# Sums over heads in a recurrence: full-width matmuls batch by batch, or four 32-column strips for two batches at a time

### Which function is being tuned?

```python
x = x + 0.5 * ffn(layernorm(x))          # shared and routed experts
def step(S, inp):                        # S: [batch, head, i, j]
    r_t, k_t, v_t = inp
    kv = k_t[..., :, None] * v_t[..., None, :]
    o = einsum('bhi,bhij->bhj', r_t, S + u[None, :, :, None] * kv)
    S = w[None, :, :, None] * S + kv
    return (S, o)
o = scan(step, 0, (r, k, v))
y = (o * g) @ Wo.T
x = x + layernorm_of(y) * ln_w + ln_b
x = x + 0.5 * ffn(layernorm(x))
```

### What does the change do?

The sums of two batches are now issued together, as one group of four matmuls. Each has 32 columns of weights instead of 128 and writes one 32-partition strip of the PSUM tile, and the four of a group go to the four strips. For that, the value that batch b takes in place u is b // 2 + 4 * (2 * (b % 2) + u) instead of 2b + u. The moving operands (128 x 256) and the count of 16 matmuls stay. The sums of batches 0 and 1 are issued where those of batch 1 stood, and so on; the last group is issued at the end. GpSimd's and VectorE's waits for a free product buffer count groups instead of batches.

```diff
+QUADS = 4
+GROUPS_OF_SUMS = D // QUADS
...
+        def value_of(b, u):
+            return b // 2 + QUADS * (UB * (b % 2) + u)
+        def sums_of(b):
+            return b // 2 + 1
...
                 if b >= RS:
-                    pool.wait_ge(sum_done, b - RS + 1)
+                    pool.wait_ge(sum_done, sums_of(b - RS))
...
-                dve.wait_ge(sum_done, BATCHES)
+                dve.wait_ge(sum_done, GROUPS_OF_SUMS)
...
-                dve.wait_ge(sum_done, BATCHES - RS)
+                dve.wait_ge(sum_done, sums_of(BATCHES - 1 - RS))
...
-                    nc.tensor.matmul(out, spread[:, b * UB + u, :], v_hi[:, :, 0:P], start=True, stop=False)
-                    mm = nc.tensor.matmul(out, spread[:, b * UB + u, :], v_lo[:, :, 0:P], start=False, stop=True)
+                    nc.tensor.matmul(out, spread[:, value_of(b, u), :], v_hi[:, :, 0:P], start=True, stop=False)
+                    mm = nc.tensor.matmul(out, spread[:, value_of(b, u), :], v_lo[:, :, 0:P], start=False, stop=True)
...
-            def sum_heads(b):
-                out = half(Y[0], 0)
-                for u in range(UB):
-                    j = b * UB + u
-                    if (b, u) == (BATCHES - 1, UB - 1):
-                        pe.wait_ge(rs_last, 1)
-                    else:
-                        pe.wait_ge(rs_done, b + 1)
-                    at = (D - 1 - j) * HEADS
-                    mm = nc.tensor.matmul(out, sum_z[:, at:at + P], rs(b)[:, u * K:(u + 1) * K, :],
-                                          start=(j == 0), stop=(j == D - 1))
+            def sum_heads(g):
+                for b in (2 * g, 2 * g + 1):
+                    for u in range(UB):
+                        if (b, u) == (BATCHES - 1, UB - 1):
+                            pe.wait_ge(rs_last, 1)
+                        else:
+                            pe.wait_ge(rs_done, b + 1)
+                        at = (D - 1 - value_of(b, u) % QUADS) * HEADS
+                        rows = slice(value_of(b, u) // QUADS * P // QUADS, (value_of(b, u) // QUADS + 1) * P // QUADS)
+                        mm = nc.tensor.matmul(half(Y[0], 0)[rows], sum_z[:, at:at + P // QUADS],
+                                              rs(b)[:, u * K:(u + 1) * K, :], start=(g == 0), stop=(g == GROUPS_OF_SUMS - 1))
                 mm.then_inc(sum_done, 1)
...
-                if b:
-                    sum_heads(b - 1)
+                if b and b % 2 == 0:
+                    sum_heads(b // 2 - 1)
...
-            sum_heads(BATCHES - 1)
+            sum_heads(GROUPS_OF_SUMS - 1)
```

More of the change, by code:

```diff
@@ L86 @@
 BATCHES = D // UB
+QUADS = 4
+GROUPS_OF_SUMS = D // QUADS
+assert QUADS * GROUPS_OF_SUMS == D and 2 * UB == QUADS
 C_BIAS = 0
```

### Where does the old version spend its time?

The page is one execution under the profiler, slowest core; times in us unless marked ns, Lnnn a source line. Parts: engine busy times, 40 slices in busy tenths (PEclk is TensorE's granted clock), DMA queues, the critical chain, the costliest instruction groups (busy, mean ns, idle before and its releaser), DMA issues.

```text
span 128.8 us, 2338 instructions; the slowest of 8 cores (127.8 to 128.8 us)
## 1 busy us (share of the span) xinstructions
PE 118.9 (92%) x860; PEld 110.1 (85%) x860; DVE 83.2 (65%) x169; ACT 61.6 (48%) x115; POOL 41.8 (32%) x50
## 2 busy tenths in 40 slices
PE   5969996999999999998998999997889999999991
PEld 5949996999899999998896899875689888998991
DVE  0686899669796677757367699996364664440441
ACT  3559157595743963354498769500017313131320
POOL 4010000472515443243732268878000042133100
PEclk9999999999999999999999999999999999999999
DMA  4899972774788327991000000000000000000001
GB/s 98 192 281 287 301 279 66 189 235 164 183 266 262 107 41 234 271 313 45 5 0 0 0 0 0 5 3 0 0 3 0 5 0 0 0 0 0 5 0 41
DMA packets 4187, 12.50 MB, mean 97 GB/s; under 512 B 592, under 2 KB 1232, under 8 KB 4048
## 3 DMA queue, kind: packets, MB, share of 16 engines
q1 hardware_dynamic: 3888, 12.19, 32.1%
q10 hardware_dynamic: 288, 0.16, 0.4%
HBM read 12.22 MB, written 0.13 MB: 96 GB/s over the span
## 4 chain that ended last, share of the span: by engine, by line
PE 37%; POOL 18%; issue 18%; DVE 13%; ACT 6%; DMA 5%; SPq 0%; POOLq 0%; DVEq 0%; ACTq 0%
POOL sil L392 12%; PE G L1090 5%; DMA raw<-in_w 5%; PE U L1090 5%; PE Y L1033 4%; POOL raw L428 4%; PE Y L1035 4%; PE Y L1034 4%; DVE w_lo L712 3%; PE G L1094 2%; PE U L1094 2%; PE T L1106 2%; POOL sil L428 2%; PE G L1142 2%; PE Y L1196 2%
## 5 line engine op out<-in xcount | busy, mean ns | idle before, releaser
L392 POOL TENSOR_TENSOR sil<-sil,cb 128x512 f32<-128x512 f32 (+1 forms) x11 | 16.9, 1538 | 38.0 <-ACT sil L510 22.0
L712 DVE TENSOR_TENSOR w_lo<-raw,w_hi 128x1024 fp32r<-128x1024 f32 (+2 forms) x21 | 22.9, 1104 | 1.4 <-ACT w_hi L503 1.4
L1033 PE MATMUL Y<-w_hi,turned_sb 128*128 128x256 f32 x75 | 21.9, 292 | 2.0 <-DVE w_lo L712 1.6
L510 ACT ACTIVATE sil<-G 128x512 f32<-128x512 f32 (+2 forms) x21 | 11.6, 554 | 23.6 <-PE G L1035 14.3
L1034 PE MATMUL Y<-w_hi,turned_sb 128*128 128x256 f32 x75 | 21.0, 279 | 0.0
L1035 PE MATMUL Y<-w_lo,turned_sb 128*128 128x256 f32 x75 | 21.0, 279 | 0.0
L503 ACT CAST w_hi<-raw 128x1024 fp32r<-128x1024 f32 (+2 forms) x20 | 19.0, 972 | 1.1 <-DMA raw<-in_w 1.0
L523 ACT CAST turned_sb<-T 128x512 fp32r<-128x512 f32 (+2 forms) x21 | 11.3, 539 | 16.0 <-PE T L1106 8.9
L1033 PEld LDWEIGHTS Y<-w_hi,turned_sb 128*128 128x128 f32 x75 | 14.2, 189 | 3.0 <-DVE turned_sb L758 2.1
L732 DVE TENSOR_TENSOR T<-sil,U 128x512 f32<-128x512 f32 (+1 forms) x14 | 8.9, 638 | 10.2 <-POOL sil L392 10.1
L758 DVE TENSOR_TENSOR turned_sb<-T,turned_sb 128x512 fp32r<-128x512 f32 (+2 forms) x21 | 13.2, 630 | 3.2 <-ACT turned_sb L523 3.2
(11 more groups left out here) (176 smaller groups left out, 261.6 us busy)
## 6 DMA issues: line engine op xcount, KB each, us to landing
raw<-in_w SPq DMA_DIRECT2D x15, 512.0 KB, 5.4
aw<-in_aw SPq DMA_DIRECT2D x1, 1280.0 KB, 10.7
raw<-in_w SPq DMA_DIRECT2D x3, 384.0 KB, 6.6
raw<-in_w SPq DMA_DIRECT2D x3, 256.0 KB, 3.7
cst<-in_consts SPq DMA_DIRECT2D x1, 514.5 KB, 6.7
x<-in_x ACTq DMA_DIRECT2D x1, 128.0 KB, 3.2
x<-in_x SPq DMA_DIRECT2D x1, 128.0 KB, 3.0
power_t<-in_decay_rows SPq DMA_DIRECT2D x1, 128.0 KB, 7.0
```

The costliest lines, as they stand in the source:

```text
L392: nc.gpsimd.tensor_tensor(by, by, weight, ALU.mult).then_inc(scaled_done, 1)
L510: nc.scalar.activation(sil[:, s % SR, 0:n], G[s % 2][:, 0:n], ACT.Silu).then_inc(sil_done, 1)
L712: nc.vector.tensor_tensor(piece(w_lo, i), raw[:, i % RAW, 0:n], piece(w_hi, i).bitcast(F32), ALU.subtract).then_inc(lo_done, 1)
L1033: nc.tensor.matmul(out, m_h, w_h, start=first, stop=False)
```

### How long did it take before?

| | us |
|---|---|
| time, median of 3 (lowest, highest) | 130.77 (130.43, 131.19) |
| time of the profiled execution | 130.62 |
| its span, slowest core | 128.8 |
| spans of the 8 cores | 127.8 to 128.8 |
| PE busy | 118.9 (92%) |
| DVE busy | 83.2 (65%) |
| POOL busy | 41.8 (32%) |
| granted TensorE clock | 1.0 on every core |

### What happened to the run time?

The edit cost 1.1% of the run time.

The changed kernel took 132.42 us (median; 132.10 to 132.79) against 130.84 us (130.43 to 131.19) of the kernel before: the ratio is 1.0113, with a 95% interval of 1.0094 to 1.0132. It is slower by 1.1%.

A forecast was written before the change was run, and what follows sets the result against it. The prediction took VectorE's pace to bound the batches, with only the last sums on the path. It took 0.35 us of gain there, all on the path, and forecast 130.4 us, range 129.8 to 131.5.

The forecast's parts named there:

- Which work bounds the batches: From 84 to 88 us, batches run at VectorE's pace, busy 2.00 of 2.00 us, TensorE waiting; only the last sums on the path.
- The gain at the end: Last batch's sums: strips side by side save 0.44 us with whole overlap, 0.22 us with less; 0.35 us taken.
- The spread for batch 5: Behind the delayed sums of batch 0: stays inside 0.46 us slack with overlap; without, 0.2 to 0.5 us delay for VectorE.
- Shorter sums there free time that nobody waits for: In the batches from 84 to 88 us, TensorE waits for products, so shorter sums before the last gain nothing.
- strongest way to slower: Around the recurrence's end, idler TensorE drops the clock to 0.5, stretching Wo and warming matmuls: about 132.2 us; all slower 0.21.

### Why was the prediction wrong?

**The main cause.** The forecast was 130.4 us; the kernel took 132.4 us, 1.1% more than before. The strips made the sums of the last batches so short that TensorE stood idle for 1.09 us before each of two of them, where it had been 0.47 and 0.57 us, and the granted clock fell from 1.00 to 0.50. In the profiled execution it did so on five of eight cores, on all five between 88 and 91 us, where the recurrence ends; over six executions the mean clock was below 0.99 on 36 of 48 cores, and of the executions without a profile only this mean is known. Filling just those two gaps with four matmuls each gave 130.46 us and a mean clock of 0.997 or more on all 80 cores; taking three sums out of the kernel before, without any strips, gave the same fall of the clock and 133.36 us.

**Which work bounds the batches: right.** The forecast was that the batches go at VectorE's pace and only the last sums count. The kernel with strips and eight more matmuls in the two gaps took 2.86 us from GpSimd's last two products to VectorE's product with the gate, no more than the 2.90 us without them, and with two batches grouped at full width the time was the same as before (131.03 us, ratio 1.0001).

**The gain at the end: the mechanism right, the size a little low.** For what the last sums gain when strips run side by side, the forecast took 0.35 us, between 0.22 us (half of the overlap) and 0.44 us (all of it). From GpSimd's last two products to the gate product it went from 3.35 to 2.90 us on the slowest cores, 0.45 us less, which is the forecast's figure for full overlap. With the clock kept by filling the gaps, the kernel with strips took 130.46 us beside 130.91 us of the one before, 0.45 us less (ratio 0.9946, interval 0.9924 to 0.9968). The Trainium skill, page "TensorE: Matmul & The Clock Gate", section "Measured speedup vs the span model", lists a measured speedup of 2.38 times for three column tiles (M=32, N=512) run together. The trace agrees in kind: eight instructions in four strips (batches 0 and 1) took 0.79 us here, where eight of full width took 2.00 us, 2.5 times as long.

**The spread for batch 5: right.** Grouping moves the sums of batch 0 back to those of batch 1, right ahead of TensorE's spread of v for batch 5. The forecast said that with overlap the spread still ends before VectorE takes it up. In the slowest core after, the spread ended at 81.26 and VectorE took it at 82.08.

**The step that failed: "Shorter sums there free time that nobody waits for".** That holds for the order of the work and not for the clock. TensorE was busy for 1.53 and 1.43 us of two stretches of 2 us before the end, and after the change for 0.86 and 0.72 us. The prediction named the fall of the clock as its strongest way to slower and gave it about 132.2 us, near the 132.42 us measured, but it left it out of the likeliest case and gave all of slower only 0.21. The row that spoke for it was at hand: a TensorE that already stood idle a quarter of the time, just ahead of a chain at whose head stand Wo and the warming matmuls (28 instructions behind Wo whose result nobody reads). The forecast's sum held nothing for the clock; the runs put 2.36 us in that place on the slowest core.

**What the low clock costs: 2.36 us on the slowest core.** From the product with the gate to the transposition of the normalised rows it took 7.48 us instead of 5.12 us. Wo took 2.07 us instead of 1.13 us, so that its result came 0.94 us later. The other 1.42 us are a queue: the 28 warming instructions took 5.29 instead of 3.29 us, and the normalised rows, ready at 96.62, were transposed from 98.10, behind them, 1.48 us later, where they had been taken up 0.06 us after they were ready. Matmuls that were put there to hold the clock, and held nothing up at full clock, cost more than Wo once it had fallen. What fewer of them would do wasn't tried.

**Why the time shows it always, though a quarter of the cores escaped.** The 12 cores of 48 with the full clock had a median span of 128.1 us, the 22 with the lowest mean clock (0.972 to 0.974) 130.1 us, and each execution had at least two of the latter. The time is that of the slowest core.

**What fell of the rivals.** Issuing two batches together isn't needed for the loss: with strips and the sums batch by batch the time was 132.39 us, ratio 1.0110. Nor are narrow matmuls or changes of the array's shape: the kernel without them but with three sums fewer lost 1.6%, and the one with strips, changes of shape and filled gaps gained 0.3 to 0.5%. Whether matmuls of 32 columns do as much for the clock as full ones of the same busy time wasn't tried; the fillers were of full width. Nor do the runs tell the matmuls from their loads of weights, whose busy time from 86 to 88 us fell too, from 0.95 us before to 0.14 us with strips and 0.31 us with three sums fewer, while the fillers brought it to 1.17 us.

### What carries over to other kernels?

Before work is taken from a TensorE that waits for other engines, look in the windows at how idle it already is, and at what follows: if the next stage on the path is TensorE's, the saved time may be lost again at half the clock. Where the shorter work does pay, as the last sums do here, keep it and fill the new gaps with matmuls that nobody waits for; sum and filler are priced separately from the same rows. Look at the clock and span of every core, since one of eight that drops is enough to set the time.

### What did the runs show of the hardware that was not expected?

- How narrow the margin was. Three matmuls fewer, of about 1.03 - 0.60 = 0.43 us each, moved the count of cores with a mean clock below 0.99 from 1 in 184 to 19 in 32. One execution of the kernel before had a core at 0.985, and it was the slowest of its 23, at 132.12 us against a median of 130.91 us.
- The clock fell although TensorE never stood idle for more than 1.09 us at a time on the slowest core from 84 us to the fall.
- The fall comes at other places on other cores of the same execution: core 0 was at 0.50 in all of 88 to 90 us, core 1 from just after 90 us, and cores 3, 4 and 7, with the same instructions, not there at all.
- A change between array shapes is cheap here. From the first of the four identity matmul instructions to the first sum behind them it was 85.67 - 85.22 = 0.45 us at full width (before) and 85.61 - 85.07 = 0.54 us with strips (after), 0.09 us more on the slowest cores. The Trainium skill, page "TensorEngine Tiling (Array Packing)", section "Key Properties", says that a change of mode drains the engine; the traces here fit a short drain, as 0.09 us is all that differs at that place.
